# Softmax normalisers of two pairs of heads computed in one step of 128x8 instead of two of 128x4

**Profiler page.** One profiled execution on the slowest core, in us unless ns is written; L12 is line 12 of the kernel. 1 busy time (PEld: TensorE's weight loads), 2 busy tenths in 40 slices (PEclk: granted clock), 3 DMA queues, 4 the chain that ended last, 5 costly groups with the idle time before them and its releaser, 6 DMA issues. The chain is left out here.

```text
span 961.5 us, 23750 instructions
## 1 busy us (share of the span) xinstructions
PE 922.0 (96%) x8031; PEld 808.3 (84%) x8031; DVE 764.9 (80%) x2898; ACT 596.2 (62%) x1845; POOL 422.0 (44%) x791
## 2 busy tenths in 40 slices
PE   5899999999999999999999999999999997999995
PEld 3578998989898988889898989898988786888885
DVE  5766878787878788797878787878787886878875
ACT  4255757576667575766666666767575675555553
POOL 3413345353544443535344444444353633345344
PEclk9899999999999999999999999999999999999998
DMA  9100000000000000000000000000000020000001
GB/s 323 47 2 4 3 1 2 2 2 2 2 1 2 2 2 1 2 1 2 2 2 2 2 2 2 1 2 2 2 2 2 17 84 1 23 22 34 31 22 44
DMA packets 12771, 16.90 MB, mean 18 GB/s; under 512 B 556, under 2 KB 11461, under 8 KB 12664
## 3 DMA queue, kind: packets, MB, share of 16 engines
q1 hardware_dynamic: 11960, 13.35, 4.1%
q10 hardware_dynamic: 704, 2.17, 0.6%
HBM read 11.22 MB, written 4.19 MB: 16 GB/s over the span
## 5 line engine op out<-in xcount | busy, mean ns | idle before, releaser
L1339 POOL TENSOR_SCALAR s<-s,neg_em,inv 128x256 f32<-128x256 f32 x512 | 279.9, 561 | 0.1
L926 ACT ACTIVATE s<-s,neg_m 128x256 f32<-128x256 f32 x512 | 254.4, 501 | 0.0
L1121 DVE CUSTOM_DVE_ANT_0 s<-ps_st,masks 128x256 f32<-128x256 f32 x512 | 186.2, 419 | 0.6 <-issue 0.6
L1336 POOL TENSOR_TENSOR r<-em,inv 128x12 f32<-128x12 f32 x128 | 27.4, 214 | 355.3 <-DVE inv L1153 355.3
L663 PE MATMUL ps_st<-ident,s 128*128 128x128 f32 x1024 | 134.7, 275 | 3.6 <-DVE m L1121 2.6
L924 ACT ACTIVATE em<-neg_m 128x4 f32<-128x4 f32 x128 | 26.6, 208 | 175.8 <-DVE neg_m L1126 175.8
L699 PE MATMUL ps_row<-pt,v 128*64 128x128 f32 (+1 forms) x1536 | 125.3, 312 | 0.7 <-DVE ot_lo L1139 0.7
L663 PEld LDWEIGHTS ps_st<-ident,s 128*128 128x128 f32 x1024 | 112.8, 141 | 13.5 <-issue 7.6
L1133 DVE COPY pt<-ps_st 128x512 f32<-128x512 f32 x128 | 87.4, 684 | 35.8 <-PE ps_st L663 33.9
L699 PEld LDWEIGHTS ps_row<-pt,v 128*64 128x64 f32 x1536 | 91.4, 137 | 27.7 <-issue 1.1
L926 ACT ACTIVATION_READ_ACCUMULATOR s<-s,neg_m 128x1 f32 x512 | 98.4, 192 | 0.0
(11 more groups left out here) (244 smaller groups left out, 2383.3 us busy)
## 6 DMA issues: line engine op xcount, KB each, us to landing
x_res<-in_x SPq DMA_DIRECT2D x8, 512.0 KB, 10.3
out<-f_y SPq DMA_DIRECT2D x16, 256.0 KB, 2.1
raw_k<-in_wk ACTq DMA_DIRECT2D x1, 1024.0 KB, 7.9
raw_v<-in_wv SPq DMA_DIRECT2D x1, 1024.0 KB, 10.3
raw_q<-in_wq ACTq DMA_DIRECT2D x1, 1024.0 KB, 11.4
raw_o<-in_wo SPq DMA_DIRECT2D x1, 1024.0 KB, 10.4
f_int_gate<-in_w_gate SPq DMA_DIRECT2D x1, 768.0 KB, 4.8
f_int_up<-in_w_up SPq DMA_DIRECT2D x1, 768.0 KB, 8.1
```

What stands on the lines that cost most here:

```text
L926: last = nc.scalar.activation(s[:, slot, u, :], s[:, slot, u, :], ACT.Exp, bias=neg_m[:, slot, u:u + 1], accum_out=total[:, slot, u:u + 1])
L1121: nc.vector.tensor_tensor_reduce(out=s[:, slot, u, :], in0=ps_st[k % 2][h][:, tile * WIN:(tile + 1) * WIN], in1=masks[:, at:at + WIN], sca ...
L1339: last = nc.gpsimd.tensor_scalar(s[:, slot, u, :], s[:, slot, u, :], neg_em[:, slot, u:u + 1], inv[:, slot, u:u + 1], ALU.add, ALU.mult)
```

**Timings so far.**

| what | value |
|---|---|
| time, median of 3 runs | 963.1 us (962.64 to 963.22) |
| the profiled execution | 963.33 us, span 961.5 us |
| TensorE (PE) busy | 922.0 us, 96% of the span |
| VectorE (DVE) busy | 764.9 us, 80% |
| ScalarE (ACT) busy | 596.2 us, 62% |
| GpSimd (POOL) busy | 422.0 us, 44% |
| granted TensorE clock | 0.99 of full speed on average |
| GpSimd, scale one unit of a pair (L1339), 128x256 | x512, mean 561 ns |
| GpSimd, the small product of a pair (L1336), 128x12 | x128, mean 214 ns |
| VectorE, `inv` of a pair (L1153), 128x4 | x128, median 178 ns |
| passes of one chunk in mid kernel, TensorE, j = 0, 1, 2, 3 | 10.00, 10.35, 9.84, 15.75 us, of which PE busy 10.00, 10.08, 9.81, 15.75 |

**Reference program.**

```python
def reference(x, Wq, bq, Wk, bk, Wv, bv, Wo, bo, w_gate, w_up, w_down):   # x: 2 x 2048 x 256
    def attn(x):                                   # 16 heads of 64
        Q, K, V = (split(x @ W + b) for W, b in ((Wq, bq), (Wk, bk), (Wv, bv)))
        scores = einsum('bhid,bhjd->bhij', Q, K)
        band = abs(j - i) <= 64
        columns = where(band, scores, 0.0)
        out = softmax(columns, axis=-1) @ V
        return out @ Wo + bo
    def ffn(x):                                    # hidden 768, weights int / 127
        return (silu(x @ wg.T) * (x @ wu.T)) @ wd.T
    x = x + layernorm(attn(layernorm(x)))
    return x + layernorm(ffn(layernorm(x)))
```

**Change tried.**

`normalisers` takes a pass instead of a pair and works on both slots of its pairs at once (128x8). It stands where the second pair's call stood, and the first pair's call is gone; at the end of the attention the same is done for the last two passes. GpSimd waits for the one signal of a pass before it scales either of its pairs. The semaphores count passes instead of pairs.

```diff
-            def normalisers(k):
+            def normalisers(macro):
 
-                slot = k % SLOTS
-                dve.wait_ge(em_done, k + 1)
-                nc.vector.tensor_scalar(neg_em[:, slot, :], em[:, slot, :], -1.0, None, ALU.mult)
-                dve.wait_ge(exp_done, k + 1)
-                nc.vector.scalar_tensor_tensor(out=denom[:, slot, :], in0=em[:, slot, :], scalar=float(N - WIN),
-                                               in1=total[:, slot, :], op0=ALU.mult,
+                first = 2 * macro % SLOTS
+                slots = slice(first, first + 2)
+                dve.wait_ge(em_done, 2 * macro + 2)
+                nc.vector.tensor_scalar(neg_em[:, slots, :], em[:, slots, :], -1.0, None, ALU.mult)
+                dve.wait_ge(exp_done, 2 * macro + 2)
+                nc.vector.scalar_tensor_tensor(out=denom[:, slots, :], in0=em[:, slots, :], scalar=float(N - WIN),
+                                               in1=total[:, slots, :], op0=ALU.mult,
                                                op1=ALU.add).then_inc(norm_chain, 1)
-                dve.wait_ge(norm_chain, k + 1)
-                nc.vector.reciprocal(inv[:, slot, :], denom[:, slot, :]).then_inc(norm_done, 1)
+                dve.wait_ge(norm_chain, macro + 1)
+                nc.vector.reciprocal(inv[:, slots, :], denom[:, slots, :]).then_inc(norm_done, 1)
...
                 if output_here:
-                    for k in pairs_of(masked_now):
-                        normalisers(k)
+                    normalisers(masked_now)
...
-                if in_range(masked_now) and not output_here:
-                    normalisers(2 * masked_now)
...
                 if in_range(masked_now) and not output_here:
-                    normalisers(2 * masked_now + 1)
+                    normalisers(masked_now)
...
-            normalisers(old_a)
             convert("gate")
-            normalisers(old_b)
+            normalisers(MACROS - 2)
             mask(last_a)
             mask(last_b)
-            normalisers(last_a)
...
-            normalisers(last_b)
+            normalisers(MACROS - 1)
...
             def scale_weights(k):
 
                 slot, c, p = k % SLOTS, k // PAIRS, k % PAIRS
-                pool.wait_ge(norm_done, k + 1)
+                pool.wait_ge(norm_done, k // 2 + 1)
```

**Effect.** New time over old: 1.006, so slower.

The change makes the kernel slower: 969.01 us (967.82 to 970.08) against 963.1 us (961.59 to 963.89), medians of five runs each; ratio 1.006, 95% interval 1.0046 to 1.0075. The profiled execution took 969.79 us, its span 967.9 us.

A forecast was written before the change was run, and what follows sets the result against it. The prediction took TensorE to bound these passes, its two waits of 3.1 and 5.5 us to sum to at most 8.6 us, and about three quarters of that as gain: 956.5 us, between 952 and 963; faster 0.72.

The forecast's parts named there:

- What bounds these passes: TensorE, idle about half a microsecond per 45.9 us chunk: 0.22 us before a projection, 0.29 us before the transposes.
- The wait put down to GpSimd was VectorE's: Ahead of the transposes, 5.5 us over the kernel: a delay of VectorE, whose mask ends 0.12 us before they start.
- The removed VectorE instructions give nothing by themselves: At the second pair's place VectorE waits for ScalarE's exponentials, before and after the change; no gain from fewer instructions.
- The later scaling is just in time: In j = 1 pairs scaled by about 483.2 and 485.5 us, just ahead of their transposes; more slack after j = 0, 2, 3.
- The collision that moves: GpSimd's residual starts later, about 474.75 us; `neg_m` waits one scaling step, at most 0.56 us; VectorE gains about 0.7 us in j = 1.
- The size of the gain: Both TensorE waits, 3.1 + 5.5 us, give at most 8.6 us; about three quarters of it taken.
- The way to the other side: Second `neg_m` behind the residual, late pairs delay TensorE in j = 1, 2: 0.3 us per 16 chunks, 968 us; slower 0.12.

**Why the prediction was wrong.**

The main cause: with both scalings behind the second pair's normalisers, GpSimd's residual (1.28 us) is the next instruction behind the scaling step in which VectorE asks for the second `neg_m` of pass j = 1. (A chunk of tokens has four passes of two pairs of heads, j = 0 to 3; `neg_m`, one for each pair, is the negated row maxima that ScalarE waits for.) That instruction of 0.17 us then takes 1.42 us, VectorE's copy of the values out of PSUM behind it is late, and the wait of TensorE's next projection for that copy grows from 3.1 to 10.8 us over the kernel. With the residual alone moved ahead of the scalings, the changed kernel took 955.98 us instead of 969.01; with the old normalisers and only GpSimd's start delayed, it took 968.35.

- **What bounds these passes: TensorE, right; the size of its idle time was misread.** The forecast had about 0.5 us of a 45.9 us chunk, in two places, and both moved: 0.22 us ahead of a projection grew to 0.73, 0.29 us ahead of the transposes of j = 2 shrank to 0.17. Those 0.17 us of idle weight load, for which the profile names no releaser, stayed in every run in which the wait shrank, so about 2.2 of the 5.5 us (13 times 0.17) were not to be had.
- **The wait put down to GpSimd was VectorE's: borne out.** It stood ahead of the transposes of j = 2 and was read as a late mask. With the change GpSimd finishes the weights of their first pair 1.3 us ahead of them, where it was 2.5 us before (480.98 for 483.46), and yet only the 0.17 us are left.
- **The removed VectorE instructions give nothing by themselves: right.** VectorE is busy 19 us less, and the kernel gained no time; VectorE still idles until ScalarE's exponentials (65.6 us in total ahead of `denom`). With the 192 instructions kept and only GpSimd's start delayed, the time was the same within the spread, 968.35 us against 969.01; this holds beside the collision, and the same comparison without it was not run.
- **The later scaling is just in time: right, with more room than forecast.** In the changed kernel a chunk's first pair, whose small product starts at 485.45 us, is scaled by 487.80 and transposed at 489.13; no run lost time there in mid kernel.
- **The collision that moves: right up to the last step, and that step decided.** The forecast had the first `neg_m` freed from the residual (0.96 us before; 0.21 after), and the second asked for shortly before GpSimd reaches the residual. It then said that `neg_m` "waits for one scaling step, at most 0.56 us", that is, that it goes ahead of the residual. It was asked for at 479.95 us, the scaling ended at 480.09, the residual got in first, and `neg_m` ended only behind it, at 481.37. So the two `neg_m` of j = 1 took 1.63 us together (0.21 + 1.42) where they had taken 1.13 (0.96 + 0.17): VectorE lost 0.5 us in j = 1 where it was to gain 0.7, and TensorE's wait for the value copy grew by as much (0.73 - 0.22). I had seen a small VectorE instruction slip in between two of GpSimd's scaling steps and took that for a rule.
- **The size of the gain without that step: not shown, and the close number is in part luck.** The changed kernel with its residual ahead of the scalings took 955.98 us, near the forecast of 956.5, but that is another kernel, and its gain is not three quarters of the two waits. Its pass j = 1 is 0.65 us shorter than before (9.73 against 10.38), more than the 0.34 us of idle time that went (0.22, and 0.29 less 0.17): the delayed projection moved forward by 0.37 us (from 3.61 to 3.24 us behind the first transposes of its pass), so the profile's idle time understated that delay, as it overstated the other. How much of the gain the merged normalisers earn, and how much the freed `neg_m`, was not separated: the kernel before with its residual elsewhere was not tried.
- **The way to the other side** was this collision, at 968 us, but it was given 0.12. It was half right: `neg_m` did fall behind the residual, but what held up TensorE was the value copy, ahead of a projection of j = 1, and not the late pairs; ahead of the transposes of j = 2 a wait shrank.

That VectorE waits for GpSimd here fits the Trainium skill, "SBUF — State Buffer", section "SBUF: two separate sides": a GpSimd instruction and a VectorE instruction in a two-port mode share a port pair as an exclusive lock, and whoever starts first holds it for the whole instruction. The trace agrees on the length: `neg_m` ends 0.04 us behind the residual; in which mode it ran, no run here shows. The same section counts VectorE instructions with two SBUF inputs among those that block, against a GpSimd instruction that reads SBUF; the `neg_m` rewritten to that form, which waited 1.44 us, agrees. Which of two waiting instructions comes next is a separate matter: here `neg_m` came next when a further scaling step stood behind the running one, and not when the residual did.

**What to carry to other kernels.**

When a change delays a chain on GpSimd, follow it to the last instruction of the chain, here a residual of 1.3 us that nobody waits for, and ask which small VectorE instruction will meet it; what is off the critical path can still hold up VectorE, and through it TensorE. Here an instruction of 0.17 us with copies behind it made TensorE's wait 0.5 us longer in nearly every chunk. Where the forecast hangs on which of two engines gets in first, look in the traces for the same pair of instructions, in the same order: that `neg_m` slips in ahead of a scaling step did not carry over to the residual. Or place the long instruction where its engine waits anyway: with the residual moved ahead of the scalings, into time in which GpSimd waits for the normalisers, a loss of 6 us became a gain of 7.

**What was not expected of the hardware.**

- It was no matter of who asks first within a tenth of a microsecond. In the traces of the six kernels a `neg_m` asked for during a scaling step was done at most 0.09 us behind that step whenever a further scaling step stood next, 204 times of 204. Where the residual stood next, in three of these kernels, it sat out the residual 42 times of 42. In 39 of them it was asked for 0.14 to 0.17 us ahead of the end of the scaling (1.41 to 1.44 us long), in three near the end of the attention 0.48 to 0.52 us ahead (1.76 to 1.78 us), as here in the changed kernel, where the last scaling ended at 758.51 us. Why it comes in ahead of a scaling step and not ahead of the residual stays open.

```profile
758.02 1.76 DVE L1126 TENSOR_SCALAR neg_m<-m 128x4 f32<-128x4 f32 x1
```

```profile
756.34 2.17 POOL L1335 TENSOR_SCALAR s<-s,neg_em,inv 128x256 f32<-128x256 f32 x4
758.47 1.28 POOL L1346 TENSOR_TENSOR x_res<-x_res,y 128x512 f32<-128x512 f32 x1
```

- Rewriting `neg_m` from a tensor_scalar into a scalar_tensor_tensor with two SBUF inputs does not free it: 0.94 us beside the residual in the kernel before, where the old form took 0.96.
